# Attention block: two query blocks of three transposed by VectorE and 16 transfers, one on TensorE; natural key blocks; scores copied 768 columns at a time

### Which function is being tuned?

```python
# x (8, 256, 48, 48) f32; conv1x1(x, w, b) = einsum('bchw,oc->bohw', x, w) + b
theta = conv1x1(x, w1, b1).reshape(B, -1, 128)    # (8, 2304, 128)
phi   = conv1x1(x, w2, b2).reshape(B, 128, -1)    # (8, 128, 2304)
g     = conv1x1(x, w3, b3).reshape(B, -1, 128)    # (8, 2304, 128)
att   = softmax(einsum('bnc,bcm->bnm', theta, phi), axis=-1)
y     = einsum('bnm,bmc->bnc', att, g).reshape(B, 128, 48, 48)
out   = x + conv1x1(y, w4, b4)
```

### What was edited?

Query blocks 0 and 1 are now turned by VectorE, in six spans of 768 columns (3 per query block), and one set of 16 transfers, 144 KB each, moves both, issued once all six turns are done. TensorE transposes query block 2 alone, two key blocks per PSUM bank. Key blocks are natural (128 neighbouring keys); g therefore goes through DRAM (`g_rows`), stored per chunk and loaded back in 6 parts. Rounding and rests work on pairs of key blocks: ScalarE and GpSimd handle 512 columns of the moved blocks at a time, ScalarE and VectorE 256 of the one that TensorE turned. Scores are copied two units (768 columns) at a time, out of 4 banks. The weighing lags by 4 ticks instead of 3, the result ring has 2 buffers instead of 3. Cut to its core:

```diff
-    SLOTS = 3
-    RING = 4
+    DUBS = UNITS // 2
+    STEP_DUBS = GROUP * DUBS
+    PAIR = 2
+    PAIRS = BLOCKS // PAIR
+    TURNED = 2
+    RING = 3
     XS = 3
-    RES = 3
-    LAG = 3
+    RES = 2
+    LAG = 4
...
-    unit_tick = [t for t, n in enumerate((2, 1, 1, 2, 1, 2, 1, 2, 1, 2, 1, 2)) for _ in range(n)]
+    unit_tick = [t for t, n in enumerate((2, 2, 2, 2, 2, 2, 1, 1, 1, 1, 1, 1)) for _ in range(n)]
...
-    QUAD_AT = {7: 0, 8: 1, 10: 2, 11: 3}
+    SPAN = BLOCKS // PARTS
+    MOVED = 2
+    TURN_AT = {4 + q * PARTS + k: (q, k) for q in range(MOVED) for k in range(PARTS)}
+    MOVES = QUADS * QUADS
...
+        def banks(s, d):
+            return 2 * ((s + d) % 2)
+        def moved_pair(s, k):
+            return prob[:, s % 2, 0:MOVED, :].rearrange("p q (r t a) -> p q r (t a)", r=QUADS, t=BLOCKS)[
+                :, :, :, PAIR * k * QUAD:PAIR * (k + 1) * QUAD]
+        def ring_block(tensor, t):
+            return tensor[:, t // PAIR % RING, :, :, t % PAIR, :].rearrange("p q r a -> p (q r) a")
...
             def move_squares(steps_before, s):
-                for k in range(QUADS):
-                    sp.wait_ge(quad_turned, QUADS * steps_before + k + 1)
-                    for r, b in [(k, b) for b in range(k + 1)] + [(r, k) for r in range(k)]:
-                        sp.dma_start(prob[b * QUAD:(b + 1) * QUAD, s % 2, 0, r * QUAD_COLS:(r + 1) * QUAD_COLS],
-                                     quads[r * QUAD:(r + 1) * QUAD, b, :, :].rearrange("p t a -> p (t a)")
+                sp.wait_ge(span_turned, MOVED * PARTS * (steps_before + 1))
+                for r in range(QUADS):
+                    for b in range(QUADS):
+                        sp.dma_start(prob[b * QUAD:(b + 1) * QUAD, s % 2, 0:MOVED, r * BLOCKS * QUAD:(r + 1) * BLOCKS * QUAD],
+                                     quads[r * QUAD:(r + 1) * QUAD, :, b, :, :].rearrange("p q t a -> p q (t a)")
                                      ).then_inc(block_moved, 16)
...
-                    for q in range(1, GROUP):
-                        last_mm = nc.tensor.transpose(ps_t[:, t % SLOTS, (q - 1) * MID:q * MID],
-                                                      prob[:, s % 2, q, t::BLOCKS], ident[:, :])
+                    if t % PAIR == 0:
+                        for j in range(PAIR):
+                            last_mm = nc.tensor.transpose(ps_t[:, (PAIRS * g_step + k) % TURNED, j * MID:(j + 1) * MID],
+                                                          prob[:, s % 2, MOVED, (t + j) * MID:(t + j + 1) * MID], ident[:, :])
...
+                    if t % PAIR == 0:
+                        act.wait_ge(turned, PAIRS * g_step + k + 1)
+                        nc.scalar.activation(ring_turned(pt_hi, k), turned_pair(g_step, k), ACT.Copy).then_inc(hi_ready, 1)
+                    else:
+                        if t == 1:
+                            act.wait_ge(block_moved, 16 * MOVES * (g_step + 1))
+                        nc.scalar.activation(ring_moved(pt_hi, k), moved_pair(s, k), ACT.Copy).then_inc(hi0_ready, 1)
...
-                nc.vector.tensor_scalar(prob[:, s % 2, q, part * UNIT:(part + 1) * UNIT], ps_s[:, u % SLOTS, 0:UNIT],
+                nc.vector.tensor_scalar(prob[:, s % 2, q, part * 2 * UNIT:(part + 1) * 2 * UNIT].rearrange("p (u c) -> p u c", u=2),
+                                        ps_s[:, at:at + 2, 0:UNIT],
                                         1.0, None, ALU.mult, ALU.max,
...
-                src = prob[:, s % 2, 0, b * QUAD_COLS:(b + 1) * QUAD_COLS].rearrange("p (e t) -> p t e", t=BLOCKS)
-                nc.vector.transpose(quads[:, b, :, :], src).then_inc(quad_turned, 1)
+                nc.vector.transpose(quads[:, q, :, k * SPAN:(k + 1) * SPAN, :].rearrange("p b t a -> p t b a"),
+                                    prob[:, s % 2, q, k * PART:(k + 1) * PART].rearrange("p (t b e) -> p t b e", t=SPAN, b=QUADS)
+                                    ).then_inc(span_turned, 1)
...
+                        if t == min(TURN_AT):
+                            dve.wait_ge(block_moved, 16 * MOVES * (g_step + 1))
+                        turn_span(g_step + 1, s + 1, *TURN_AT[t])
```

More of the change, by code:

```diff
@@ L46, in nonlocal_block @@
     STEP_UNITS = GROUP * UNITS
-    SLOTS = 3
-    RING = 4
+    DUBS = UNITS // 2
[4 more added lines that the diff above has]
+    RING = 3
     XS = 3
-    RES = 3
-    LAG = 3
+    RES = 2
+    LAG = 4
     GPARTS = 6
     GPART = BLOCKS // GPARTS
-    assert GPART * MID == COLS
+    assert GPART * MID == COLS and PART == BLOCKS // PARTS * MID
     assert MID == P and PIX == BLOCKS * MID and BLOCKS == GROUP * STEPS and PIX == UNITS * UNIT
-    assert STEP_UNITS % SLOTS == 0 and BLOCKS % SLOTS == 0 and (BLOCKS * STEPS) % RING == 0
-    assert STEPS % RES == 0 and STEPS % XS == 0 and STEPS % 2 == 0 and LAG <= SLOTS < RING
+    assert UNITS % 2 == 0 and BLOCKS % PAIR == 0 and (STEP_DUBS * STEPS) % 2 == 0 and PAIRS % RING == 0
+    assert STEPS % RES == 0 and STEPS % XS == 0 and STEPS % 2 == 0 and LAG <= PAIR * (RING - 1)
     CHUNKS = {1: (0, 1), 2: (2, 3), 3: (4,), 4: (5,)}
@@ L65, in nonlocal_block @@
     T_PROJ = 12
-    unit_tick = [t for t, n in enumerate((2, 1, 1, 2, 1, 2, 1, 2, 1, 2, 1, 2)) for _ in range(n)]
+    unit_tick = [t for t, n in enumerate((2, 2, 2, 2, 2, 2, 1, 1, 1, 1, 1, 1)) for _ in range(n)]
     UNITS_AT = {t: [u for u in range(STEP_UNITS) if unit_tick[u] == t] for t in range(T_PROJ)}
+    DUBS_AT = {t: [u // 2 for u in UNITS_AT[t] if u % 2] for t in range(T_PROJ)}
     EXP_AT = {unit_tick[UNITS * (q + 1) - 1] + 1 + p: (q, p) for q in range(GROUP) for p in range(PARTS)}
@@ L73, in nonlocal_block @@
     HALF = STEPS // 2
-    G_AT = [GPART * (part + 1) + LAG for part in range(GPARTS)]
-    G_AT = [t + (t == BLOCKS) for t in G_AT]
+    G_AT = [(GPART * (part + 1) + LAG + 1) // 2 * 2 for part in range(GPARTS)]
     assert len(unit_tick) == STEP_UNITS and max(unit_tick) < T_PROJ and max(EXP_AT) < BLOCKS and T_PROJ + 3 * 2 <= BLOCKS and SPLIT_STEP < STEPS - 1 and len(EXP_AT) == GROUP * PARTS
     assert G_AT[-1] < 2 * BLOCKS
-    QUAD_COLS = PIX // QUADS
-    QUAD_AT = {7: 0, 8: 1, 10: 2, 11: 3}
+    SPAN = BLOCKS // PARTS
+    SPAN_COLS = SPAN * QUAD
+    MOVED = 2
+    TURN_AT = {4 + q * PARTS + k: (q, k) for q in range(MOVED) for k in range(PARTS)}
+    MOVES = QUADS * QUADS
     X_AT = (3, 5)
@@ L128, in nonlocal_block @@
         inv_sum = sb("inv_sum", [P, 2, GROUP])
-        quads = sb("quads", [P, QUADS, BLOCKS, QUAD])
-        pt_hi = sb("pt_hi", [P, RING, COLS], F32R)
-        pt_lo = sb("pt_lo", [P, RING, COLS], F32R)
+        quads = sb("quads", [P, MOVED, QUADS, BLOCKS, QUAD])
+        pt_hi = sb("pt_hi", [P, RING, GROUP, QUADS, PAIR, QUAD], F32R)
+        pt_lo = sb("pt_lo", [P, RING, GROUP, QUADS, PAIR, QUAD], F32R)
         y_t = sb("y_t", [P, COLS])
@@ L135, in nonlocal_block @@
         res = sb("res", [P, RES, KC, COLS])
-        ps_s = ps("ps_s", [P, SLOTS, BANK])
-        ps_t = ps("ps_t", [P, SLOTS, BANK])
+        ps_s = ps("ps_s", [P, 4, BANK])
+        ps_t = ps("ps_t", [P, TURNED, BANK])
         ps_y = ps("ps_y", [P, BANK])
@@ L174, in nonlocal_block @@
         g_ready = sem("g_ready")
+        g_out = [sem(f"g_out{i}") for i in range(2)]
+        g_back = [sem(f"g_back{i}") for i in range(GPARTS)]
         scores_copied = sem("scores_copied")
@@ L214, in bank, with ring_moved, ring_turned, turned_pair @@
             i = FIRST_PROJ.index((c, part)) % FIRST_BANKS
[L215 to L226, removed]
+            return (ps_t[:, 0, :], ps_t[:, 1, :], ps_o, ps_y)[i][:, 0:COLS]
+        def banks(s, d):
[3 more added lines that the diff above has]
+                :, :, :, PAIR * k * QUAD:PAIR * (k + 1) * QUAD]
+        def ring_moved(tensor, k):
+            return tensor[:, k % RING, 0:MOVED, :, :, :].rearrange("p q r j a -> p q r (j a)")
+        def ring_turned(tensor, k):
+            return tensor[:, k % RING, MOVED, :, :, :].rearrange("p r j a -> p j r a")
+        def turned_pair(steps_before, k):
+            return ps_t[:, (PAIRS * steps_before + k) % TURNED, 0:PAIR * MID].rearrange("p (j r a) -> p j r a", j=PAIR, r=QUADS)
+        def ring_block(tensor, t):
+            return tensor[:, t // PAIR % RING, :, :, t % PAIR, :].rearrange("p q r a -> p (q r) a")
         def has_next(s, last):
@@ L248, in move_squares, with store_g, load_g @@
             def move_squares(steps_before, s):
-                for k in range(QUADS):
-                    sp.wait_ge(quad_turned, QUADS * steps_before + k + 1)
-                    for r, b in [(k, b) for b in range(k + 1)] + [(r, k) for r in range(k)]:
-                        sp.dma_start(prob[b * QUAD:(b + 1) * QUAD, s % 2, 0, r * QUAD_COLS:(r + 1) * QUAD_COLS],
-                                     quads[r * QUAD:(r + 1) * QUAD, b, :, :].rearrange("p t a -> p (t a)")
-                                     ).then_inc(block_moved, 16)
```

(146 more changed lines are left out.)

43 lines of the change are left out of this document (13 added, 30 removed).

### What did one profiled run look like?

One profiled execution on the slowest core, in us unless ns is written; L12 is line 12 of the kernel. 1 busy time (PEld: TensorE's weight loads), 2 busy tenths in 40 slices (PEclk: granted clock), 3 DMA queues, 4 the chain that ended last, 5 costly groups with the idle time before them and its releaser, 6 DMA issues.

```text
span 1452.9 us, 26049 instructions
## 1 busy us (share of the span) xinstructions
PE 1385.7 (95%) x8496; PEld 1342.1 (92%) x8496; DVE 1167.9 (80%) x3439; ACT 993.4 (68%) x2888; POOL 712.1 (49%) x1123
## 2 busy tenths in 40 slices
PE   7899999999999999999999999999999999999997
PEld 7799998999899998999989999999999999998996
DVE  5867898778987788777888778887788877888885
ACT  3666767667676777676767667676667766677675
POOL 3455545554545545555465544655446554463333
PEclk9899999999999999999999999999999999999999
DMA  3232223422233222322332223223332333222321
GB/s 96 63 113 77 66 57 85 121 66 68 66 101 95 66 75 70 108 77 68 83 82 86 79 74 88 77 79 85 80 85 66 88 90 81 81 57 78 85 62 59
DMA packets 78119, 115.68 MB, mean 80 GB/s; under 512 B 15264, under 2 KB 53408, under 8 KB 77984
## 3 DMA queue, kind: packets, MB, share of 16 engines
q1 hardware_dynamic: 63968, 94.69, 25.0%
q10 hardware_dynamic: 14016, 19.34, 3.7%
HBM read 38.47 MB, written 18.87 MB: 39 GB/s over the span
## 4 chain that ended last, share of the span: by engine, by line
PE 56%; DVE 40%; issue 1%; SPq 1%; DMA 1%; ACT 0%; POOL 0%; DVEq 0%; ACTq 0%
DVE prob L683 14%; DVE quads L714 13%; PE ps_t L501 8%; PE ps_s L384 8%; PE ps_s L382 7%; PE ps_s L383 7%; DVE pt_lo L705 7%; PE ps_y L382 6%; PE ps_y L384 6%; PE ps_y L383 6%; PE ps_s L390 4%; DVE y_lo L696 3%; DVE phi_hi L673 1%; PE ps_o L433 1%; SPq L254 1%
## 5 line engine op out<-in xcount | busy, mean ns | idle before, releaser
L354 POOL TENSOR_TENSOR pt_lo<-prob,pt_hi 128x128 fp32r<-128x128 f32 x864 | 398.3, 466 | 569.8 <-ACT pt_hi L635 569.6
L683 DVE TENSOR_SCALAR_CACHE_REDUCE prob<-ps_s 128x384 f32<-128x384 f32 x864 | 456.8, 549 | 161.1 <-PE ps_s L384 116.0
L630 ACT ACTIVATE pt_hi<-ps_t 128x256 fp32r<-128x256 f32 x864 | 331.8, 384 | 344.2 <-PE ps_t L501 342.8
L569 ACT ACTIVATE prob<-prob,neg_max 128x768 f32<-128x768 f32 x432 | 404.2, 936 | 52.3 <-DVE neg_max L688 52.3
L705 DVE TENSOR_TENSOR pt_lo<-ps_t,pt_hi 128x256 fp32r<-128x256 f32 x864 | 355.7, 415 | 44.8 <-ACT pt_hi L630 44.4
L501 PE MATMUL ps_t<-ident,prob 128*128 128x128 f32 x1728 | 345.1, 281 | 37.5 <-DVE pt_lo L705 37.5
L501 PEld LDWEIGHTS ps_t<-ident,prob 128*128 128x128 f32 x1728 | 317.3, 199 | 57.3 <-DVE pt_lo L705 56.1
L382 PE MATMUL ps_y<-pt_hi,g_hi 128*128 128x384 f32 x864 | 364.8, 422 | 2.9 <-ACT y_t L575 2.8
L382 PE MATMUL ps_s<-phi_hi,th_hi 128*128 128x384 f32 x864 | 301.7, 349 | 3.8 <-DVE prob L683 3.2
L384 PE MATMUL ps_s<-phi_hi,th_lo 128*128 128x384 f32 x864 | 294.3, 341 | 0.0
L384 PE MATMUL ps_y<-pt_hi,g_lo 128*128 128x384 f32 x864 | 293.5, 340 | 0.0
(11 more groups left out here) (88 smaller groups left out, 1451.0 us busy)
## 6 DMA issues: line engine op xcount, KB each, us to landing
prob<-quads SPq DMA_DIRECT2D x768, 72.0 KB, 2.0
xc<-x SPq DMA_DIRECT2D x48, 384.0 KB, 3.8
res<-x SPq DMA_DIRECT2D x48, 384.0 KB, 3.3
out<-res ACTq DMA_DIRECT2D x47, 384.0 KB, 2.8
out<-res ACTq DMA_DIRECT2D x2, 192.0 KB, 1.9
b_row<-b ACTq DMA_DIRECT2D x1, 192.0 KB, 7.4
w<-w1t ACTq DMA_DIRECT2D x1, 128.0 KB, 4.4
wf<-w2t SPq DMA_DIRECT2D x1, 128.0 KB, 4.2
```

Of the source, the lines that this page charges most:

```text
L354: nc.gpsimd.tensor_tensor(pt0(pt_lo, slot), turned_block(s, key), pt0(pt_hi, slot).bitcast(F32), ALU.subtract).then_inc(lo0_ready, 1)
L569: nc.scalar.activation(prob[:, s % 2, q, cols], prob[:, s % 2, q, cols], ACT.Exp, bias=neg_max[:, s % 2, q:q + 1], accum_out=part_sum[:, s ...
L630: nc.scalar.activation(pt_hi[:, slot, MID:COLS], ps_t[:, t % SLOTS, 0:COLS - MID], ACT.Copy).then_inc(hi_ready, 1)
L683: nc.vector.tensor_scalar(prob[:, s % 2, q, part * UNIT:(part + 1) * UNIT], ps_s[:, u % SLOTS, 0:UNIT], 1.0, None, ALU.mult, ALU.max, accu ...
```

### How long did it take before?

| what | us |
|---|---|
| median of 3 runs | 1453.73 |
| profiled execution, its own time | 1454.7 |
| its span | 1452.9 |
| PE (TensorE matmul) busy | 1385.7 (95%) |
| DVE (VectorE) busy | 1167.9 (80%) |
| ACT (ScalarE) busy | 993.4 (68%) |
| POOL (GpSimd) busy | 712.1 (49%) |
| L714 turns of squares, x192, 576 columns | 240.2 (1251 ns each) |
| L683 score copies, x864, 384 columns | 456.8 (549 ns each) |
| L501 transposes on TensorE, x1728 | 345.1 |
| L254 transfers, x768, 72 KB each | 2.0 from issue to landing |

### What was predicted before the run?

The prediction took TensorE to bound the kernel: 1454 us less 99 for spared transposes gives 1355, and the loop of moves eats the recovered idle time and a little more, making 1360 us, range 1310 to 1465.

### What happened to the run time?

Change in run time: +11.9%.

The changed kernel takes 1627.46 us (median of 4 runs, 1621.61 to 1631.76) against 1453.75 us before in the same comparison: the ratio is 1.1189, 95% interval 1.1152 to 1.1226, so it is 12% slower. The profiled execution spans 1630.0 us.

The account below looks back on a forecast made before the run.

Parts of the forecast that it names:

- the loop of turns and transfers: Per step, moves after the sixth turn, then ScalarE's rounding, six exponentials and the last turn: forecast at 24 to 26 us.
- the predicted 1360: Forecast time of the whole changed kernel in us: 1355 from TensorE's saving, plus a little for the loop.
- TensorE bounds the kernel: TensorE, busy 25.40 of 26.70 us in a step without projection, was taken to set the kernel's time.
- 2.07 us a step: TensorE's forecast saving from dropping one transpose of two, 18 x 0.115 us; 99 us over 48 steps.
- A turn of 768 columns: VectorE's turn of one span, forecast at the score copy's pace, 0.96 us; six cost 5.8 us against 4.7.
- Turns of 1.56 us: VectorE's turns if they keep 2.03 ns a column; six would add 3.6 us to the loop.
- the slower side: Slow turns with moves at 14 us: 30 us or more every step, about 1500 us; chance of slower 0.20.
- The moves: Sixteen transfers of 144 KB after the sixth turn: 0.59 us per issue, 2.0 landing, 11.4 us, perhaps 13.
- the rest of the loop: From the moves' landing through ScalarE's rounding and six exponentials to the end of the last turn: about 12 us.
- The sum: The forecast's account: TensorE 99 us less, VectorE about 19 us a step, moves' loop 24 to 26 us.

### Why was the prediction wrong?

The main cause of the outcome is a queue order that the prediction never looked at. Natural key blocks make g travel through DRAM, and the load of part 1 of the next image's g stands in SyncE's queue behind the 16 transfers of squares. It started at 633.61 us, 14 us after TensorE had freed its place at about 619.6. GpSimd stands at it for 14.15 us in order, and everything it owes TensorE stands with it. One step per image, the boundary step in which the next image begins, takes 46.7 us instead of 26.8. With the six g loads of an image issued from ScalarE's queue, and nothing else changed but GpSimd's splits of g two ticks later, the kernel went from 1627 to 1504 us: 123 of the 174 us lost.

The second cause is the loop of turns and transfers, which is longer than TensorE's work in a step without projection (a plain step). With half of the transfers left out of the kernel that has the stall removed, it took 1399 us, 106 us less. The remaining 39 us to the predicted 1360 are mostly steps that did not get shorter by what TensorE was spared.

- *TensorE bounds the kernel, and half of the transposes gone give 2.07 us a step, 99 us in all.* The size is nearly right, the bound does not survive the change. With the stall removed and half of the transfers left out TensorE was busy 1299 us in all against 1386 before, 87 less. The plain step took 24.5 us, 2.0 less than before, and TensorE was busy 1.8 us less in it. But per image that kernel gained only 6.5 us and not 12.4 (170.9 us against 177.4): the four steps with projection became 1.2 us shorter on average, the boundary step not at all. GpSimd, which takes the rests of two query blocks instead of one and was 0% of the chain before, was 14% of it. What GpSimd costs was not isolated.
- *A turn of 768 columns takes 0.96 us.* Nearly right: 0.89 us in the chain of waits, 1.16 ns a column against 2.03 before. Turns of 1.56 us, on which the slower side rested, did not come about. The Trainium skill, "SBUF — State Buffer", section "Door 1: The DMA port swizzle", says that accesses within a line of 16 bytes run at full rate and that each step to a new line costs. The old turn read every 18th element and the new one reads neighbours, so the trace agrees; but the order of writing changed as well, and no run here separates the two.
- *The moves take 11.4 to 13 us, the rest of the loop about 12, the loop 24 to 26 us, no more than TensorE needs.* Here the step that was argued came out short in both parts. In one step of the changed kernel the moves took 14.6 us: fourteen issues of 0.60 us, 0.64 apart, and one that took 1.66 make 10.7 us, and the sixteenth landed 3.9 us after its issue. The median landing is 3.1 us, where 72 KB took 2.0; in that step out, res and x transfers ran on the same DMA engines as well. In a plain step of the kernel without the boundary stall the moves took 15.3 us and the rest of the loop 13.9. (The terms as given, 11.4 to 13 and 12, make 23.4 to 25 us.) So the loop was 28.8 to 29.5 us, and plain steps, which should have taken 24.4, took 2.3 to 3 us longer than before. With 8 transfers instead of 16 they took 24.5, and the kernel without the boundary stall went from 1504 to 1399 us. All 16 turn a gain into a loss of 50 us even where the boundary stall is gone.
- *The sum has TensorE, VectorE and the moves, and nothing else is in the way.* This is the step that failed first of all. It put the g trip at nothing: five loads per boundary with waits of their own, in a queue that also carries the moves, and with an in-order engine as their reader. That was worth 123 us, more than the 99 us that the change was to gain. With the g loads out of the way the kernel still took 1504 us, so the loop is a failure of its own.
- *The slower side.* It was given 0.20 and about 1500 us, for turns that stay slow with moves at 14 us. The moves did take 14.6 us, the turns did not stay slow. Without the boundary stall the kernel is in fact at 1504 us, but through the transfers and a longer rest of the loop; that the two numbers agree is luck.

How the two limits of the transfers share the loop is half settled. With the boundary stall removed, and all 16 issued but half of the bytes, the kernel took 1432 us, with half of both 1399 us. So halving the bytes saved 72 us, and halving the number of issues after that 33 us more. With all bytes, and the issue shared between SyncE's and ScalarE's queues, the DMA engines stayed busy 90% and more for about 12 us and the landing grew to up to 8.1 us. The Trainium skill, "DMA: Bandwidth & Descriptors", section "Issuing engines are not separate DMA queues", says that transfers from different engines run on the same 16 DMA engines and interleave; the trace agrees. It adds that a second issuing engine saves only the time that the sequencer takes to issue. Here that saving was lost again: ScalarE stood for 8.4 us in a step (395 us in 47 steps), and the kernel took 1751 us.

### What carries over to other kernels?

When a change gives an old tensor a new way through a queue, write the queue's order down, entry by entry, and ask for each entry what it stands behind and which in-order engine reads it. The g loads behind the transfers cost 123 us, more than the 99 us that the change was to gain. When a copy is doubled in bytes, add issue, bytes and the last landing, and compare the whole loop with the step that has the least other work, since that step sets the loss. An engine with work of its own on the path is a bad place to issue long runs of transfers from.

### What did the runs show of the hardware?

- In the stall at the image boundary TensorE had 1.35 us of work in 16 us, and its granted clock was 0.66 on average. It was 0.50, the 1.2 GHz level, over the next 4 us, 0.81 over the 6 us after those, 0.74 over another 6.5 us in which TensorE again had gaps, and 1.00, the 2.4 GHz level, over the 6.5 us behind them. At the lower level matmuls of 384 columns followed each other at 0.32 us in place of 0.18. So the stall of 14 us came with a slower start behind it and with two shorter waits for g, of 2.40 and 4.18 us, and the boundary step lost 20 us.
- Transfers between partitions, 32 rows of two runs of 2304 bytes each, moved about 200 GB/s with the 16 DMA engines busy 90% and more. Each takes about 0.60 us of SyncE's queue at 72 and at 144 KB alike. Issued from two queues at once, 8 took 5.8 us on SyncE's and 6.4 us on ScalarE's.
- VectorE's 32 x 32 turns of float32 went from 2.03 to 1.16 ns a column when the source became contiguous in runs of 32 and the order of writing changed with it.
